# A layer normalisation between two phases: its last step on ScalarE with a scale and a bias per token, in place of VectorE

**Trace summary.** The page is one execution under the profiler, slowest core; times in us unless marked ns, Lnnn a source line. Parts: engine busy times, 40 slices in busy tenths (PEclk is TensorE's granted clock), DMA queues, the critical chain, the costliest instruction groups (busy, mean ns, idle before and its releaser), DMA issues.

```text
span 1405.9 us, 26628 instructions
## 1 busy us (share of the span) xinstructions
PE 1262.9 (90%) x8312; PEld 985.6 (70%) x8312; DVE 1095.4 (78%) x3448; ACT 749.5 (53%) x1956; POOL 649.3 (46%) x645
## 2 busy tenths in 40 slices
PE   2789999999999999999999999999974947999997
PEld 1578878888888888888888888888863833444443
DVE  2678888888888888888888887888642267888886
ACT  2455666666556666655666665655431003666664
POOL 4444444555454445555544445543210002777776
PEclk9999999999999999999999999999995558999999
DMA  2000000001000000000000000100001000222221
GB/s 79 31 17 16 24 31 25 24 30 34 24 24 24 33 24 26 31 31 24 24 25 32 24 27 26 34 25 10 17 9 61 0 1 23 75 75 75 80 78 44
DMA packets 36167, 46.28 MB, mean 33 GB/s; under 512 B 4432, under 2 KB 20944, under 8 KB 36048
## 3 DMA queue, kind: packets, MB, share of 16 engines
q1 hardware_dynamic: 31952, 36.33, 7.8%
q0 software_dynamic: 4096, 8.40, 2.1%
HBM read 19.02 MB, written 17.30 MB: 26 GB/s over the span
## 4 chain that ended last, share of the span: by engine, by line
PE 37%; DVE 30%; issue 15%; POOL 12%; ACT 4%; DMA 1%; DVEq 1%; POOLq 0%; ACTq 0%; SPq 0%
PE bank L551 5%; DVE x L878 4%; DVE st L864 3%; DVE conv_k L887 3%; PE bank L573 3%; POOL Vn L448 3%; POOL Vn L445 3%; POOL Vn L446 3%; PE bank L634 2%; DVE conv_v L887 2%; PE bank L485 2%; POOL qg L454 2%; PE bank L505 2%; PE bank L702 2%; PE bank L482 2%
## 5 line engine op out<-in xcount | busy, mean ns | idle before, releaser
L702 PE MATMUL bank<-w,kT 128*128 128x512 f32 x512 | 221.4, 594 | 1.0 <-DVE wt L1143 1.0
L374 POOL TENSOR_TENSOR rstd<-ms,minus_half 128x4 f32<-128x4 f32 x32 | 32.2, 1007 | 350.1 <-DVE ms L1028 350.1
L702 PEld LDWEIGHTS bank<-w,kT 128*128 128x128 f32 x512 | 95.3, 189 | 126.6 <-issue 103.6
L551 PE MATMUL bank<-T,Bt 128*128 128x128 f32 x1280 | 178.1, 282 | 4.8 <-ACT T L768 2.1
L551 PEld LDWEIGHTS bank<-T,Bt 128*128 128x128 f32 x1280 | 157.7, 192 | 28.1 <-ACT T L768 18.5
L387 POOL DMA_INDIRECT h_in<-table_dram,idx x128 | 125.1, 977 | 57.6 <-issue 31.1
L1000 DVE TENSOR_TENSOR Ym<-bank,cst 128x512 f32<-128x512 f32 x160 | 109.2, 683 | 40.8 <-PE bank L551 40.8
L844 ACT ACTIVATE Kd<-bank,gcur 128x128 f32<-128x128 f32 x256 | 68.3, 408 | 134.6 <-PE bank L702 94.5
L768 ACT ACTIVATE T<-bank 128x512 f32<-128x512 f32 x128 | 76.5, 597 | 116.7 <-PE bank L573 116.7
L573 PE MATMUL bank<-Ym,Rl 128*128 128x128 f32 x768 | 108.2, 284 | 26.0 <-DVE Ym L1000 16.5
L782 ACT ACTIVATE Rl<-bank 128x512 f32<-128x512 f32 x128 | 75.9, 593 | 92.6 <-PE bank L560 92.6
(11 more groups left out here) (181 smaller groups left out, 3204.0 us busy)
## 6 DMA issues: line engine op xcount, KB each, us to landing
hall<-h_in SPq DMA_DIRECT2D x32, 256.0 KB, 2.3
x_dram<-x2T SPq DMA_DIRECT2D x32, 256.0 KB, 2.0
kT<-x_dram SPq DMA_DIRECT2D x32, 256.0 KB, 2.7
out_dram<-qg SPq DMA_DIRECT2D x32, 256.0 KB, 2.4
h_in<-table_dram,idx POOLq DMA_INDIRECT x128, 2.5
w<-weights_dram SPq DMA_DIRECT2D x1, 844.5 KB, 4.7
cst<-consts_dram SPq DMA_DIRECT2D x1, 768.0 KB, 6.1
logit_dram<-lg SPq DMA_DIRECT2D x32, 16.0 KB
```

The source lines that it names most:

```text
L374: pool.tensor_tensor(dst, src, minus_half[:, :], ALU.pow).then_inc(dst_ready, 1)
L551: mm = pe.matmul(PY[:, cols(c)], Bt[:, q % 2, c], T[:, c], start=True, stop=True)
L702: mm = pe.matmul(bank[2 * c + k][:, :], xb[:, q, c * D:c * D + D], w[:, W_EXP + PE_BANK * k:W_EXP + PE_BANK * (k + 1)], start=True, stop=True)
```

**Starting point.**

| | before |
|---|---|
| median of 3 runs | 1407.48 us (1405.63 to 1408.21) |
| span of the profiled execution | 1405.9 us |
| PE busy | 1262.9 us (90%) |
| DVE busy | 1095.4 us (78%) |
| ACT busy | 749.5 us (53%) |
| POOL busy | 649.3 us (46%) |
| the chain that ended last | PE 37%, DVE 30%, issue 15%, POOL 12%, ACT 4% |
| granted clock of TensorE, 200 us from 500 us on | 1.00 |

**Task.**

```python
def _layernorm(x, eps=1e-05):
    m = jnp.mean(x, axis=-1, keepdims=True)
    v = jnp.var(x, axis=-1, keepdims=True)
    return (x - m) / jnp.sqrt(v + eps)

h = table[x]                                  # embedding rows
h = h + gated_delta_net(_layernorm(h))        # projections, conv, a scan over chunks, gate, output projection
h = h + moe(_layernorm(h))                    # gate logits, Sinkhorn over all tokens, top tokens of each of 8 experts
```

**Change tried.** x2 = (h - mean) * rs is made as rs * h + (-mean * rs). DVE makes the bias, nb2 = -mean * rs, for the four chunks in one operation on 128x4; four activations on ACT with scale and bias from SBUF make x2, in slot 9. They stand in ACT's program ahead of the project stage's silu of v in the same slot, and ahead of slot 10. The four operations of DVE are gone. A semaphore, ln2_bias, leads from DVE to ACT; x2_ready now comes from ACT.

```diff
+        nb2 = sb("nb2", [D, NC])
...
@@ ACT, finish_part
                 if slot == 4:
                     act.wait_ge(s["on_tp"], n + 1)
                     act.activation(onT[:, :], PD[:, :], ACT.Copy).then_inc(s["onT_ready"], 1)
+                if slot == 9:
+                    act.wait_ge(s["ln2_bias"], n + 1)
+                    for c in range(NC):
+                        a = act.activation(x2[:, c], hall[:, bass.ds(n, 1), c].rearrange("p a d -> p (a d)"), ACT.Identity,
+                                           bias=nb2[:, c:c + 1], scale=rs2[:, c:c + 1])
+                    a.then_inc(s["x2_ready"], 1)
...
@@ DVE
-            def normalize(src, mv, rs, dst, n, rstd_, ready):
-
-                dve.wait_ge(rstd_, n + 1)
-                for c in range(NC):
-                    a = dve.tensor_scalar(dst[:, c, :], src[:, c], mv[:, c, 0:1], rs[:, c:c + 1],
-                                          ALU.subtract, ALU.mult)
-                a.then_inc(ready, 1)
...
@@ DVE, finish_part
                 if slot == 9:
-                    normalize(h, mv2, rs2, x2, n, s["ln2_rstd"], s["x2_ready"])
+                    dve.wait_ge(s["ln2_rstd"], n + 1)
+                    dve.scalar_tensor_tensor(out=nb2[:, :], in0=mv2[:, :, 0], scalar=-1.0, in1=rs2[:, :], op0=ALU.mult,
+                                             op1=ALU.mult).then_inc(s["ln2_bias"], 1)
```

More of the change, by code:

```diff
@@ L240, in tower @@
             t0_p O_ready o_sq ms1_ready rstd_ready on_ready on_tp onT_ready
-            oproj_p h2_ready ln2_stats ln2_aggr ln2_var ln2_rstd x2_ready x2_tp x2T_ready logit_p lg_ready""".split()
+            oproj_p h2_ready ln2_stats ln2_aggr ln2_var ln2_rstd ln2_bias x2_ready x2_tp x2T_ready logit_p lg_ready""".split()
         s = {n: sem(n) for n in names}
```

**After the run.** New time over old: 1.0054, so slower.

The changed kernel takes 1414.84 us (median of 4 runs, 1414.32 to 1417.47) against 1407.85 us before (4 runs beside it): a ratio of 1.0054, 95% interval 1.0041 to 1.0068. It is slower by half a per cent. The profiled executions have spans of 1411.8 and 1405.9 us, 5.9 us apart.

A forecast was written before the change was run, and what follows sets the result against it. A chain across DVE, ACT and TensorE was taken to set each sequence's end, with ACT's program order delaying T. TensorE's restart 0.2 us later in each of 32 sequences gave 6.4 us, 1414 us in all, range 1397 to 1431.

The forecast's parts named there:

- the sum: First phase, TensorE's restart at line 476: 0.2 us later in each of 32 sequences, 6.4 us, 1414 us in all.
- Taking 2.80 us out of DVE's chain is not the gain.: DVE's four normalising operations, 2.80 us, leave the chain ending each sequence; said not to be the gain, given ACT's program order.
- The bias would come 0.2 to 0.7 us after 638.41 us.: DVE in the first phase: the bias comes after knorm, at 638.41 us plus 0.2 to 0.7 us.
- The activations would take 1.17 us.: ACT, ahead of vT and T: four activations take about 1.17 us, sized by three that took 0.88 us.
- T would be there at 640.8 to 641.3 us.: ACT's T (line 770), after bias, activations and vT: there at 640.8 to 641.3 us, somewhat sooner with overlap.
- TensorE had 0.40 us to spare.: TensorE wants T for line 553 at 640.22 us and has 0.40 us to spare ahead of line 476.
- the 0.2 us of the sum: TensorE's restart at line 476, 642.32 us, comes 0.2 us later at the low end: 640.8 less 640.22 less 0.40.
- The way to be faster.: Quick bias, overlapping activations, T on time, early gate closing 0.40 us in 32 sequences: 13 us, 1395 us; faster 0.25.

**Why the prediction was right, and where its steps were off.**

The prediction was a slower kernel, 1414 us with 1397 to 1431 as its range, at a chance of 0.57; 1414.84 us was measured. The direction and its mechanism held. The agreement to a microsecond was luck: in the sum several terms were off, two of them cancelled, and one part of the loss was missing.

**The main cause.** ACT does its work in program order, and the change put a wait for DVE's bias and four activations ahead of work that TensorE needs. DVE makes the bias behind four operations of other stages (Ym, W, PT and knorm), so ACT stood idle for 1.39 us per sequence, and with the activations' 1.65 us T, a copy that TensorE's next matmuls read, came 2.1 us later. TensorE then waited 0.9 us for T in each sequence, where it had waited 0.4 us for the gate. With nothing changed but the place of the bias, first in the slot on DVE, the wait of ACT fell to 0.24 us and the kernel took 1394.9 us, a ratio of 0.990 (0.9884 to 0.9917) to the kernel before against 1.0054 (1.0041 to 1.0068) for the change. With nothing changed but the place of the four activations, behind T, it took 1401.3 us, ratio 0.9945 (0.9929 to 0.9962). So neither the work moved to ACT nor its amount made the change slow, but where it stands in the two queues.

**"Taking 2.80 us out of DVE's chain is not the gain."** Right for this change, yet I gave the relief of DVE too little, at best the 0.40 us of idle time named ahead of the transposes. With x2 made by no engine the kernel took 1388.0 us, ratio 0.9852, and a sequence 30.40 us instead of 31.23. The relief of DVE is worth 0.83 us per sequence, and the change paid 0.95 us for it: it ended at 31.35 us. Of DVE's own relief more than half came back as well: the four operations had 82.3 us of busy time in all and the bias has 4.8, but two tiny operations behind them, z and zabs, went from 13.8 us together to 54.9.

**The bias would come 0.2 to 0.7 us after 638.41 us.** It came sooner than the low end: the operation took 0.15 us, started within the end of knorm, and ended at 640.31 us in the trace after, which is 638.49 us when the 1.82 us by which that trace runs late are taken off.

**The activations would take 1.17 us.** They took 1.65 us. I had sized them by activations with a scale alone, three in 0.88 us in the kernel before; these have a scale and a bias per token. One lasts 478 ns by the median, and four 1.65 us. The Trainium skill ("ScalarE: Activation LUTs", section "What ACT_TABLE_LOAD costs") gives 186 ns plus 0.833 ns per element, about 93 ns more for each pointer operand, and an overlap of about 93 ns. For 128 elements with two such operands that is an estimate of 479 ns for one and 1.64 us for four; the trace agrees with the page.

**T would be there at 640.8 to 641.3 us.** It was done at 641.05 us on that clock (642.87 less 1.82), inside the range: the early bias made up for part of the long activations.

**TensorE had 0.40 us to spare.** This is the term that was most wrong. I took the idle time that the timeline names ahead of the transposes of xn (line 476) as the whole slack. In fact the stretch from the matmuls that read T (line 553) to those transposes took 2.10 us before and 1.33 us when every input was there, so 0.77 us were to spare. Of these 0.63 lay between the starts of lines 630 and 476 (1.06 us against 0.43), where the named idle time leaves out what following matmuls overlap, and 0.11 ahead of line 630, the transposes of x2, which waited for DVE. The matmuls that read T came 0.98 us late, where the sum had 0.58 (640.8 less 640.22); 0.77 us were absorbed, and the transposes of xn came 0.21 us late in that sequence. That this is the 0.2 us of the sum is luck: the lateness and the slack were both too small, by about the same. Over the 26 full intervals it was 0.12 us each, 3.1 us in all, and not 0.2 us in each of 32.

**The last sequences were not in the sum.** The other 3.2 us between the profiled spans arose in the last five, which the sum had at the same 0.2 us as the rest. With no other stage at work DVE's four operations took 1.11 us where bias and activations take 1.85 us (1074.99 to 1076.84 us), and in the very last sequence 0.70 us were lost, at a granted clock of 0.60 in both. The first three of the five lost 0.68, 0.30 and 0.01 us, at 1.00 in both. The last but one lost 1.50 us: TensorE waited 1.11 us instead of 0.37 for a copy of the scan stage that now stood behind the activations on ACT, and the other 0.76 us came at a granted clock of 0.86 for that sequence against 0.96. So about 2.4 us of the 3.2 go with x2 on ACT, an estimate from the two traces. The times do not confirm it: with DVE's operations put back for the last five sequences the kernel took 1416.0 us, ratio 1.0046 (1.0033 to 1.0060), which does not stand apart from the change. In its trace the wait for that copy was 0.37 us again, but DVE stood still once for 1.93 us and the clock fell sooner. What makes the clock fall sooner in one execution than in another was not tried.

**The way to be faster.** The strongest rival was a quick bias, T on time and an early gate, which would close the 0.40 us in all 32 sequences: 1395 us. The change as it stands was far from it. With the one operation moved on DVE, T was on time and 1394.9 us was measured (1409.7 for the kernel before beside it). The number agrees by luck too: an interval became 0.69 us shorter, 18 us in 26 of them, and the last five sequences took 2.5 us longer than before.

**What to carry to other kernels.**

Before work goes to an engine with idle time, see what stands behind it in that engine's program and when its input comes: ACT was only 53% busy, yet one wait of 1.39 us and 1.65 us of work put in the wrong place ate what the relief of DVE was worth, 0.83 us of 31.23 per sequence. Put the small operation that releases the other engine first in its slot (ratio 0.990 here), or the moved work behind what a third engine waits for (0.9945); the two together were not tried. And slack is not the idle time that a timeline names in one place: compare the whole stretch with its packed length.

**What the runs showed of the hardware that was not expected.**

**A tiny operation of DVE can last until POOL's operation ends.** After the change z and zabs, 128x4 each, met POOL's products. DVE, then POOL:

```profile
640.49 0.98 DVE L913 TENSOR_SCALAR z<-ab,w 128x4 f32<-128x4 f32 x1
641.50 0.96 DVE L915 SCALAR_TENSOR_TENSOR zabs<-z 128x4 f32<-128x4 f32 x1
```

```profile
640.17 1.27 POOL L430 TENSOR_TENSOR R<-Bt,cst 128x512 f32<-128x512 f32 x1
641.41 1.03 POOL L438 TENSOR_TENSOR sq<-qT 128x512 f32<-128x512 f32 x1
```

z ends at 641.47 us, 0.03 us after R; zabs ends at 642.46 us, 0.02 us after sq. Before the change, after sq had ended, they took 0.23 and 0.16 us. The four operations that the change took away behaved likewise: 2.88 us for four with POOL at work, 1.11 us in the last sequence with POOL idle. So did the bias, where it was made first in the slot: 0.77 us instead of 0.15. The Trainium skill ("SBUF — State Buffer", section "Who interferes with whom") says that DVE and GpSimd share a pair of SBUF ports as an exclusive lock, that a DVE instruction in a 2-port mode, or one with two SBUF inputs against a GpSimd instruction that reads SBUF, contends for it, and that in a 2-port mode whoever issues first has the pair for the whole instruction while the other is blocked. These rows agree with a lock: zabs and the bias have two inputs in SBUF. z and the four operations of x2 have one, and no run shows in which mode they ran. So part of what DVE gave up was time spent blocked, which ACT does not pay; but z and zabs were blocked in its place, 54.9 us of busy time in all against 13.8 before the change.

**The granted clock near the end of a phase is not the same from trace to trace.** In the last sequence but one of the first phase, 15 to 17 us long, it was 0.96 before the change, 0.86 with it and 0.84 with DVE's operations put back for the last five sequences. The stretch was 1.50 and 1.16 us longer at the lower values, of which 0.74 us in the first case were a wait for ACT. There is one trace of each kernel, so what belongs to the kernel and what to the execution stays open: over whole runs of the kernel before the granted clock was 0.948 to 0.955.
